# Routing that starts where the attention loop ends, with the packed targets routed last as a token tile of their own

## The chip, the core and the metric

The kernel runs on one core of a Trainium2 chip. The metric is the device time of one execution in microseconds (us); lower is better. Before the change the median of three runs is 975.13 us (973.86 to 975.53).

The engines are named as in the profile: PE is the matrix engine (PEld its weight loads), DVE the vector engine, ACT the activation engine, POOL the general engine, which here issues indirect DMAs (gathers and scatters by row number), and SP the engine that issues the plain DMAs. Each runs its own program in order and meets the others at semaphores.

## The reference

```python
def _L0_gnn_ref(neuron_states, adjacency, Wq, Wk, Wv):
    q = neuron_states @ Wq.T
    k = neuron_states @ Wk.T
    v = neuron_states @ Wv.T
    mask = adjacency.T
    scores = jnp.where(mask, q @ k.T, NEG)
    attn = jax.nn.softmax(scores, axis=1)
    attn = jnp.where(mask, attn, 0.0)
    return attn @ v

def _L0_ffn_ref(x, W_router, W1, b1, W2, b2):
    logits = x_flat @ W_router                       # 4096 x 8
    probs = jax.nn.softmax(logits, axis=-1)
    topk_p, topk_i = jax.lax.top_k(probs, TOP_K)     # TOP_K = 2
    topk_p = topk_p / topk_p.sum(axis=-1, keepdims=True)
    combine = (jax.nn.one_hot(topk_i, E, dtype=x_flat.dtype) * topk_p[..., None]).sum(axis=1)
    for e in range(E):
        h = jax.nn.relu(x_flat @ W1[e] + b1[e])
        y = h @ W2[e] + b2[e]
        out = out + combine[:, e:e + 1] * y
    return out.reshape(B, T, C)
x = x + _L0_gnn_ref(_layernorm(x, axis=-1), adj, Wq, Wk, Wv)
x = x + _L0_ffn_ref(_layernorm(x, axis=-1)[None], W_router, W1, b1, W2, b2)[0]
```

x is 4096 x 256 in float32; the hidden size is 1024 and there are 8 experts. adj is a random 4096 x 4096 boolean matrix with about two neighbours per target. Counted from the reference's input: the highest in-degree is 10, and 82 targets are of the kind that the kernel calls flagged (below).

## The kernel before

The kernel has five stages. **Norm** (to about 47 us): x is loaded, normalised and stored as rows in HBM (`xn_rows`). **Attention loop** (to about 269 us): 32 target tiles of 128. For each, PE turns the adjacency columns into codes, DVE's maximum search names up to K = 5 neighbours per target, POOL gathers their rows, DVE scores them, and ACT and PE weigh and project them into `z_all`. Neighbours are named by groups of eight rows, so a target with more than five neighbours, or with two in one group, is **flagged**: its result isn't complete.

**Packed tile** (269 to 394 us): the flagged targets are packed into a tile of 128 and computed again exactly. `plan_rounds` (L650 to L684) counts them and sets the number of tiles (`packed`) and of rounds (`r`, the highest flagged degree over KR = 8, rounded up). `pack_tile` (L741) makes one-hot matrices on DVE (L750), PE multiplies them with the saved masks (L1149), DVE spreads the bits to 4,096 candidates (L763, L764) and finds the first eight (L765). Each `more_round` (L709) strikes the eight out (L721), searches the next eight (L722), lets POOL gather the eight rows (L469), scores them (L726), and has ACT and PE weigh and project them (L1361 to L1365, L1136, L1141); DVE adds them up (L737). After the rounds `unpack_tile` (L770) puts the results back into the 32 tiles of `z_all`, with one product on PE (L1164) and one merge on DVE (L780) for each.

**Routing** (394 to 515 us): only then, at `attention_done` (L808), 32 token tiles go through in four batches of eight. `measure` (L821) adds z to x and takes mean and variance; ACT normalises into `xg` (L1395), PE transposes (L1192) and makes the router's logits (L1201), ACT copies them (L1403). `route` (L861) finds the two best experts on DVE, PE ranks the tokens of each expert (L1208), and DVE works out the row in `expert_in` for each token. POOL scatters 16 tiles' rows for each batch (L504). `xg` has two buffers: a batch waits until the scatter two batches ahead has landed (`xg_free`, L389). Before its first scatter POOL also splits the first expert's weights into high and low parts (L491, L493). At the end SP writes padding rows behind each expert's last token (L397), eight DMAs of 256 rows.

**Experts** (523 us to the end): for every expert, tiles of 256 of its rows are loaded (L402), sent through both layers on PE (L1238 to L1251), and added to the output by POOL's gathers and scatters (L520, L529).

The order of work is the order in which each engine's program is written out; loops are hardware loops, and the packed part stands under conditions on `packed` and `r`, whose values the engines load from `sched`.

## Time and profile before

| what | us |
|---|---|
| median of three runs | 975.13 |
| the profiled execution | 976.49 |
| its span, first to last instruction | 974.8 |
| norm and attention loop, to the last copy into `z_all` | 269.1 |
| from there to the first expert matmul | 254.1 |
| expert stage, first matmul to the end | 451.6 |

The page gives PE 728.2 us busy (75% of the span), DVE 601.7 (62%), ACT 451.1 (46%), POOL 448.5 (46%). In the page's view of 40 slices PE is at nine tenths or more in the attention loop and in the expert stage, and mostly at one to four tenths in between. A busy share is a mean over stages; the wait that ends last in a stage is read from the timeline, in which each row gives the start, the duration, the engine and line, and in brackets the idle time before it and what ended it.

### The profile page before, as it was taken

To read this page: it belongs to the slowest core of one execution; us is meant where nothing else is said; L and a number is where in the kernel's file an instruction comes from. 1 tells how busy PE (TensorE), PEld (TensorE's weight loads), DVE (VectorE), ACT (ScalarE), POOL (GpSimd) and SP (SyncE) were. 2 spreads that over 40 slices of the span, in tenths; PEclk is the share of its full clock that TensorE was granted. 3 is DMA by queue.
4 is the path that set the end of the run, shared out by engine and by line. 5 is a ranking of instruction groups with operands and counts; after the bars stand their busy time and mean duration, and the time that the engine had idled before them with its cause. 6 is when DMAs were issued, how large, how long until landed. Compare 5 with 4: busy or idle time off the path is not lost.

```text
span 974.8 us, 23481 instructions
## 1 busy us (share of the span) xinstructions
PE 728.2 (75%) x6471; PEld 661.9 (68%) x6473; DVE 601.7 (62%) x2055; ACT 451.1 (46%) x1281; POOL 448.5 (46%) x498
## 2 busy tenths in 40 slices
PE   1569999999841216364405999999999999999994
PEld 1468888888720215264405989989888988899894
DVE  8566666666437246974323768576767676686654
ACT  3545655656500110242303565565555555656663
POOL 2277777777304140537771344334333333333433
PEclk8579999999975658655556999999999999999997
DMA  9855554321000000344551422323332423212121
GB/s 293 265 141 126 129 130 125 99 63 40 18 1 22 4 0 1 130 163 143 183 192 49 142 79 101 107 87 109 102 110 82 129 79 129 63 55 65 51 69 37
DMA packets 88555, 95.37 MB, mean 98 GB/s; under 512 B 10522, under 2 KB 77602, under 8 KB 88380
## 3 DMA queue, kind: packets, MB, share of 16 engines
q1 hardware_dynamic: 69836, 60.40, 21.2%
q0 software_dynamic: 18672, 34.44, 11.2%
q8 instruction: 18, 0.29, 0.1%
q14 instruction: 29, 0.24, 0.1%
HBM read 82.64 MB, written 28.87 MB: 114 GB/s over the span
## 4 chain that ended last, share of the span: by engine, by line
PE 54%; issue 12%; DVE 11%; POOL 8%; DMA 8%; ACT 4%; DVEq 1%; POOLq 1%; SPq 0%; ACTq 0%
PE psE L1249 9%; PE psY L1088 8%; PE psH L1238 5%; PE psH L1240 5%; PE psH L1239 5%; POOL expert_in L504 4%; PE psE L1251 4%; DMA acc<-out,tok_next 4%; PE psQ L1077 3%; PE psQ L1098 3%; PE codes L1051 2%; PE psT L1060 2%; POOL out L529 2%; PE psX L1225 1%; POOL nbr L469 1%
## 5 line engine op out<-in xcount | busy, mean ns | idle before, releaser
L1427 ACT ACTIVATE z_all<-psH,b1T 128x256 f32<-128x256 f32 x296 | 142.7, 482 | 161.6 <-PE psH L1240 161.6
L1249 PE MATMUL psE<-w_parts,h_hi 128*128 128x512 f32 x552 | 209.6, 406 | 3.1 <-DVE h_lo L991 2.4
L459 POOL DMA_INDIRECT nbr<-xn_rows,idx x160 | 164.2, 1026 | 84.0 <-issue 82.2
L991 DVE TENSOR_TENSOR h_lo<-z_all,h_hi 128x256 fp32r<-128x256 f32 x296 | 123.2, 425 | 83.7 <-ACT h_hi L1428 83.5
L1238 PE MATMUL psH<-x_hi,w_hi 128*128 128x256 f32 (+1 forms) x592 | 166.4, 281 | 11.2 <-issue 8.2
L1240 PE MATMUL psH<-x_hi,w_lo 128*128 128x256 f32 (+1 forms) x592 | 166.2, 281 | 0.0
L1239 PE MATMUL psH<-x_lo,w_hi 128*128 128x256 f32 (+1 forms) x592 | 165.9, 280 | 0.0
L1251 PE MATMUL psE<-w_parts,h_lo 128*128 128x256 f32 x552 | 155.0, 281 | 0.0
L1428 ACT ACTIVATE h_hi<-psH,b1T 128x256 fp32r<-128x256 f32 x296 | 142.1, 480 | 0.0
L529 POOL DMA_INDIRECT out<-y_out,tok_now x74 | 79.0, 1068 | 112.1 <-DVE y_out L967 100.8
L1238 PEld LDWEIGHTS psH<-x_hi,w_hi 128*128 128x128 f32 x592 | 112.6, 190 | 22.3 <-issue 14.5
L1249 PEld LDWEIGHTS psE<-w_parts,h_hi 128*128 128x128 f32 x552 | 103.9, 188 | 20.6 <-issue 5.3
L1240 PEld LDWEIGHTS psH<-x_hi,w_lo 128*128 128x128 f32 x592 | 112.7, 190 | 0.0
L1239 PEld LDWEIGHTS psH<-x_lo,w_hi 128*128 128x128 f32 x592 | 112.7, 190 | 0.0
L1251 PEld LDWEIGHTS psE<-w_parts,h_lo 128*128 128x128 f32 x552 | 104.3, 189 | 0.0
L520 POOL DMA_INDIRECT acc<-out,tok_next x74 | 76.9, 1039 | 48.3 <-POOL tok_next L515 33.6
L644 DVE CUSTOM_DVE_ANT_0 prod<-q_sb,nbr 128x256 f32<-128x256 f32 x160 | 58.3, 423 | 61.5 <-ACT q_sb L1336 34.0
L1088 PEld LDWEIGHTS psY<-diag,nbr 128*128 128x128 f32 x640 | 81.3, 201 | 6.9 <-ACT diag L1318 4.9
L1088 PE MATMUL psY<-diag,nbr 128*128 128x128 f32 x640 | 81.2, 285 | 4.8 <-ACT diag L1318 4.8
L504 POOL DMA_INDIRECT expert_in<-xg,pos x64 | 63.7, 995 | 34.0 <-issue 20.9
L525 POOL COPY tok_now<-tok_next 128x2 uint32<-128x2 uint32 x37 | 9.3, 250 | 101.5 <-DMA acc<-out,tok_next 101.5
L1136 PE MATMUL psY<-diag,nbr 128*128 128x128 f32 x64 | 12.6, 387 | 55.4 <-ACT diag L1365 55.4
(290 smaller groups left out, 1288.6 us busy)
## 6 DMA issues: line engine op xcount, KB each, us to landing
adj_in<-in_adj SPq DMA_DIRECT2D x8, 2048.0 KB
w_raw<-in_L_ffn_W SPq DMA_DIRECT2D x16, 1024.0 KB, 5.5
x_in<-expert_in SPq DMA_DIRECT2D x38, 260.0 KB
x_all<-in_x SPq DMA_DIRECT2D x4, 1024.0 KB, 8.9
xn_rows<-z_all SPq DMA_DIRECT2D x4, 1024.0 KB
out<-x_all SPq DMA_DIRECT2D x4, 1024.0 KB
nbr<-xn_rows,idx POOLq DMA_INDIRECT x176, 2.4
expert_in<-pad_row SPq DMA_DIRECT2D x8, 260.0 KB, 3.3
```

The source lines that it names most:

```text
L459: pool.indirect_dma_start(nbr[:, u * K + k, :], None, xn_rows, bass.IndirectOffsetOnAxis(ap=idx[:, u, k:k + 1], axis=0), bounds_check=ROW0 ...
L504: pool.indirect_dma_start(expert_in, bass.IndirectOffsetOnAxis(ap=pos[:, b, c, u:u + 1], axis=0), xg[:, b, u, :], None).then_inc(scattered ...
L529: pool.indirect_dma_start(out, bass.IndirectOffsetOnAxis(ap=tok_now[:, q:q + 1], axis=0), y_out[:, q, :], None, bounds_check=N - 1, oob_is ...
L991: dve.tensor_tensor(h_lo[:, hc, :], h_f[:, hc, :], h_hi[:, hc, :].bitcast(F32), ALU.subtract).then_inc(hl_ready, 1)
L1088: last = pe.matmul(psY[:, c * P:(c + 1) * P], nbr[:, u * K + k, c * P:(c + 1) * P], diag[:, u % 2 * K + k, :], start=(k == 0), stop=(k == ...
L1238: pe.matmul(psH[:, hc % 4, cols], w1_hi[:, b, k, m], x_hi[:, k, cols], start=(k == 0), stop=False)
L1239: pe.matmul(psH[:, hc % 4, cols], w1_hi[:, b, k, m], x_lo[:, k, cols], start=False, stop=False)
L1240: last = pe.matmul(psH[:, hc % 4, cols], w1_lo[:, b, k, m], x_hi[:, k, cols], start=False, stop=(k == CC - 1))
L1249: pe.matmul(psE[:, q, :], h_hi[:, hc, m], w2_parts[:, b, hc].rearrange("p s c -> p (s c)"), start=(hc == 0), stop=False)
L1251: last = pe.matmul(psE[:, q, 0:C], h_lo[:, hc, m], w2_parts[:, b, hc, 0, :], start=False, stop=(hc == HC - 1))
L1427: act.activation(h_f[:, hc, :], psH[:, hc % 4, 0:T], ACT.Relu, bias=b1T[:, e * HC + hc:e * HC + hc + 1])
L1428: act.activation(h_hi[:, hc, :], psH[:, hc % 4, 0:T], ACT.Relu, bias=b1T[:, e * HC + hc:e * HC + hc + 1]).then_inc(hf_ready, 1)
```

## The change

Flagged targets are no longer put back. Their tokens are left out of the routing of the 32 token tiles: `keep` takes them out of the counts, and `hide` adds a million to their row numbers, so that the scatters' bounds check drops them. So routing needs nothing from the packed tile, and starts when the loop ends. The packed tile adds its own x rows (gathered as `xp`), is measured and routed as one more tile of 128 tokens, and is scattered last, behind the tails' padding, which grows from 256 to 384 rows for each expert. A round takes KR = 12 neighbours, as eight and four. `unpack_tile` is gone. The first expert's weights are split by ACT and DVE and no longer by POOL, and they and the second expert's are loaded later. Loops over the four batches and over the first packed tile and round are written out.

The diff, cut to its core:

```diff
-KR = 8
+KR = 12
+TOP = 8
-REGION = N + T
+REGION = N + T + P
+PAD = T + P
@@ sync
-            sp.wait_ge(attention_done, 1)
-            load_weights(0, 0)
-            load_weights(0, 1)
             store_x2(0)
             store_x2(1)
-            load_weights(1, 0)
-            load_weights(1, 1)
...
+            sp.wait_ge(attention_done, 1)
+            load_weights(0, 0)
+            load_weights(0, 1)
             sp.wait_ge(ends_known, 1)
             for e in range(E):
-                sp.dma_start(expert_in[bass.ds(end, T), :]..., pad_row[:].to_broadcast([P, TS, CX])).then_inc(tails_zeroed, 16)
+                sp.dma_start(expert_in[bass.ds(end, PAD), :]..., pad_row[:].to_broadcast([P, PAD // P, CX])).then_inc(tails_zeroed, 16)
...
+            sp.wait_ge(first_out, 48)
...
                 load_tile(before, e * REGION)
+                if isinstance(e, int) and e == 0:
+                    load_weights(1, 0)
+                    load_weights(1, 1)
@@ gpsimd
-            for m in range(2):
-                split_first(m)
+            def scatter_packed(j, rows, done):
+                i, at = which(j)
+                wait_alone(pool, placedp[i], at)
+                wait_alone(pool, xgp_ready[i], at)
+                for c in range(2):
+                    pool.indirect_dma_start(expert_in, ...(ap=pos_p[:, c, :], axis=0), rows[1], None, ...).then_inc(done, 16)
+                pool.indirect_dma_start(out, ...(ap=tok_p[:, i:i + 1], axis=0), rows[0], None, ...).then_inc(done, 16)
+            query_rows_of(0)
+            scatter(0, 0)
+            more_round(0)
+            scatter(1, 1)
+            scatter(2, 0)
+            scatter(3, 1)
...
+            with pool.If(r > 1): ...
+            with pool.If(packed > 1): ...
+            pool.wait_ge(tails_zeroed, E * 16)
+            scatter_packed(0, first_rows, first_out)
@@ vector
                 dve.wait_ge(deg_copied, NT - 2)
+                dve.wait_ge(z_copied, NT)
...
+            plan_rounds()
+            link(dve.tensor_copy(row_end[:, 1], iota_f[:, 1]))
+            measure(0, 0)
+            then_who, k_who = names(0)
+            measure(1, 1)
+            route(0, 0)
+            spread(then_who, k_who)
+            ask(0)
+            route(1, 1)
+            measure(2, 0)
+            measure(3, 1)
+            route(2, 0)
+            score_more(0, 0)
+            route(3, 1)
+            collect(0)
+            packed = dve.value_load(...)
+            r = dve.value_load(...)
+            with dve.If(r > 1): ...
+            measure_packed(0, first_rows)
+            with dve.If(packed > 1): ...
+            dve.drain().then_inc(attention_done, 1)
+            dve.tensor_copy(plan[:, 2], row_end[0:1, 1]).then_inc(ends_known, 1)
+            route_packed(0, first_rows)
...
+            for c in range(SPLITS):
+                dve.wait_ge(w_hi, c + 1)
+                dve.tensor_tensor(lo, raw, hi.bitcast(F32), ALU.subtract).then_inc(w_split, 1)
@@ tensor
+            pack_tile(0)
+            logits(0, 0)
+            query_packed(0)
+            ranks_of(0)
+            logits(1, 1)
+            ranks_of(1)
+            logits(2, 0)
+            ranks_of(2)
+            logits(3, 1)
+            ranks_of(3)
+            more_round(0)
...
+            route_packed(0, first_rows)
@@ scalar
+            route(0, 0)
+            query_packed(0)
+            route(1, 1)
+            route(2, 0)
+            route(3, 1)
+            more_round(0)
...
+            deviation_packed(0)
...
+            route_packed(0, first_rows)
+            for m in range(2):
+                act.wait_ge(w_raw[m], 16)
+                for c in range(SPLITS // 2):
+                    act.copy(hi, raw).then_inc(w_hi, 1)
```

`names`, `spread` and `ask` are the former `pack_tile` and the first half of a round; `score_more` and `collect` are the second half. `measure_packed` and `route_packed` are the same steps as `measure` and `route` on one tile. Three places show how the change moves instructions.

POOL before, from the end of the weight split (L493) to the routing's loop of scatters (L504); the rounds' gathers (L469) stand ahead of all of this:

```order
L491 CAST w_parts<-w_raw 128x2x256
L493 TENSOR_TENSOR w_parts<-w_raw,w_parts 128x2x256
L506 UNCONDITIONAL_BRANCH
L506 ISA
L322 ISA
L504 DMA expert_in<-xg,pos 34816x260 x16
```

POOL after, from the packed tile's rows (L510, L512) over the scatters (L521) and the round's gathers (L504) to the loads of `packed` and `r`:

```order
L510 DMA xt<-xn_rows,who_u 128x256
L512 DMA xp<-in_x,who_u 128x256
L521 DMA expert_in<-late,pos 35840x260 x16
L504 DMA nbr<-xn_rows,idx_more 128x256 x12
L521 DMA expert_in<-late,pos 35840x260 x48
L542 TENSOR_LOAD sched
```

The twelve gathers now stand between the first batch's scatter and the other three, and the weight split is gone from POOL (`late` is the memory in which `xg` lies).

DVE before, the end of `pack_tile` and the start of the first round, all of it ahead of any routing:

```order
L764 TENSOR_TENSOR adj_in<-adj_in,code_u 128x4096
L322 REGISTER_ALU
L765 MAX top<-adj_in 128x8
L322 REGISTER_ALU
L766 TENSOR_SCALAR tile<-lane_f,who 128x32
```

DVE after, where the same passes over the candidates (L739 to L760) stand, between the first batch's `route` (L990 is its last row) and the second's (L983 is its first):

```order
L990 TENSOR_TENSOR pos<-posq,hide 128x16
L735 TENSOR_SCALAR bits_u<-codes 128x512
L737 TENSOR_SCALAR adj_even<-bits_u 128x512 x8
L739 TENSOR_TENSOR adj_even<-adj_even,code_u 128x4096
L740 MAX top<-adj_even 128x8
L741 MEMSET z_in 128x256
L742 MEMSET run 128x1
L743 MEMSET run 128x1
L755 TENSOR_SCALAR idx_more<-top 128x8
L756 TENSOR_SCALAR off_more<-top 128x8
L758 CAST run<-top 128x1
L759 SCALAR_TENSOR_TENSOR adj_even<-adj_even,run 128x4096
```

They moved from before the routing to a point at which POOL has the first batch's scatters to issue.

SP after, from the first weights to the first padding DMAs (before, the weights stood ahead of the x stores and the second expert's too):

```order
L416 DMA z_all<-in_L_ffn_b 128x2048
L407 DMA w_raw<-in_L_ffn_W 128x2x1024
L407 DMA w_raw<-in_L_ffn_W 128x8x256
L423 TENSOR_LOAD plan
L423 ISA x2
L424 ISA
L424 DMA expert_in<-pad_row 128x3x260
```

The padding DMAs now stand directly behind two megabytes of weights.

## Rows read from the trace of the kernel before

**Rows 1.** Windows: us; busy of PE, PEld, DVE, ACT, POOL; clock, DMA share, GB/s.

```profile
429.00:515.00 86.00, 29.69 (x141) 27.84 (x140) 35.05 (x161) 18.76 (x45) 63.69 (x64) 0.50 0.47 161
523.00:974.80 451.80, 426.19 (x3028) 395.71 (x3028) 301.86 (x852) 262.94 (x668) 173.81 (x222) 0.98 0.27 87
```

**Rows 2.** Timeline: start, us, engine, line, what, [idle before]; loop end, plan.

```profile
261.70 0.24 DVE L661 TENSOR_SCALAR prod<-vals_all 128x160 f32<-128x160 f32 x1
264.02 0.18 DVE L671 TENSOR_SCALAR keep<-flag 128x32 f32<-128x32 f32 x1
268.75 0.37 ACT L1356 COPY z_all<-psQ 128x256 f32<-128x256 f32 x1 [1.22 <-PE psQ L1098]
274.30 0.18 DVE L749 CAST rank<-rank 128x32 bf16<-128x32 f32 x1 [2.73 <-issue]
```

**Rows 3.** Timeline, packing of the tile and its query.

```profile
274.63 4.43 DVE L750 TENSOR_TENSOR adj_in<-lane,rank 128x4096 bf16<-128x4096 bf16 x1 [0.15 <-DVE rank L749]
280.44 9.45 PE L1149 MATMUL codes<-masks_all,adj_in 128*128 128x512 bf16 x31 [0.24 <-issue]
295.44 0.66 PE L1153 MATMUL psT<-ident,xt 128*128 128x128 f32 x2 [5.55 <-DMA xt<-xn_rows,who_u]
296.21 2.29 DVE L764 TENSOR_TENSOR adj_in<-adj_in,code_u 128x4096 f16<-128x4096 uint16 x1
298.92 0.37 ACT L1373 COPY q_sb<-psQ 128x256 f32<-128x256 f32 x1 [2.31 <-PE psQ L1157]
```

**Rows 4.** Timeline, the first of the two rounds of eight.

```profile
304.98 4.49 DVE L721 SCALAR_TENSOR_TENSOR adj_in<-adj_in,run 128x4096 f16<-128x4096 f16 x1 [0.17 <-DVE off L720]
305.29 5.05 POOL L469 DMA_INDIRECT nbr<-xn_rows,idx  x1 [11.96 <-DVE idx L718]
310.64 1.00 POOL L469 DMA_INDIRECT nbr<-xn_rows,idx  x1 [0.30 <-issue]
326.04 2.44 ACT L1365 ACTIVATE diag<-ident,p 128x128 f32<-128x128 f32 x8
328.63 6.12 PE L1136 MATMUL psY<-diag,nbr 128*128 128x128 f32 x32 [29.83 <-ACT diag L1365]
336.63 0.48 DVE L737 SCALAR_TENSOR_TENSOR z_in<-z_in,run,psQ 128x256 f32<-128x256 f32 x1 [10.04 <-PE psQ L1141]
```

**Rows 5.** Timeline, routing of batches of eight token tiles.

```profile
394.51 1.28 ACT L1390 ACT_TABLE_LOAD   x1 [25.52 <-DVEq L808]
445.79 0.88 DVE L826 SCALAR_TENSOR_TENSOR x_all<-z_all,rl,x_all 128x256 f32<-128x256 f32 x2
452.31 0.17 DVE L843 TENSOR_SCALAR rs<-mv 128x8 f32<-128x8 f32 x1
452.33 1.59 ACT L1395 ACTIVATE xg<-x_all,rs 128x256 f32 x3 [15.01 <-SPq L389]
463.33 0.21 ACT L1403 COPY lg<-psL 128x64 f32<-128x64 f32 x1 [1.14 <-PE psL L1201]
484.24 0.20 DVE L871 COPY xg<-tok_i 128x8 int32<-128x8 int32 x1 [12.04 <-ACT lg L1403]
491.15 0.20 DVE L897 CAST pos<-posq 128x16 uint32<-128x16 f32 x1
```

**Rows 6.** Timeline, POOL's scatters and the start of the expert stage.

```profile
449.32 1.27 POOL L504 DMA_INDIRECT expert_in<-xg,pos  x1 [0.30 <-issue]
512.85 0.97 POOL L504 DMA_INDIRECT expert_in<-xg,pos  x1 [0.31 <-issue]
517.28 0.39 SPq L402 DMA_DIRECT2D x_in<-expert_in  x1
523.18 0.55 PE L1238 MATMUL psH<-x_hi,w_hi 128*128 128x256 f32 x1 [1.84 <-DVE x_lo L945]
```

**Rows 7.** Windows, as rows 1: weights alone, then pad rows beside scatters.

```profile
396.00:400.00 4.00, 0.00 (x0) 0.00 (x0) 3.93 (x15) 0.00 (x0) 0.70 (x1) 0.79 0.96 374
494.00:504.00 10.00, 0.00 (x0) 0.00 (x0) 1.81 (x9) 0.00 (x0) 7.56 (x9) 0.50 0.88 297
```

More of the change, by code:

```diff
@@ L61 @@
 MAX_TILES = 2 * N // T + E
-REGION = N + T
+REGION = N + T + P
+PAD = T + P
+HIDE = 1e6
 SW = 512
@@ new lines, in one_hots @@
+            def one_hots(j):
+                then, k = steps(hot_step, j * HOT)
+                then(dve.tensor_copy(rank16[:], rank[:]))
+                for c in range(4):
+                    w = slice(c * XL, (c + 1) * XL)
+                    dve.tensor_tensor(oh_in[:, w], lane16[:].unsqueeze(1).to_broadcast([P, XL, P]),
+                                      rank16[:, w].unsqueeze(2).to_broadcast([P, XL, P]), ALU.is_equal).then_inc(in_ready, 1)
+                then(dve.tensor_scalar(rank[:], rank[:], -float(P), None, ALU.add))
+                assert k[0] == HOT
@@ new lines, in spread @@
+            def spread(then, k):
+                then(dve.tensor_scalar(bits_u[:], codes[:, 0, :], 2.0, None, ALU.mult))
+                for b in range(BITS):
+                    ins = dve.tensor_scalar(codes_in[:, b], bits_u[:], b, 1, ALU.logical_shift_right, ALU.bitwise_and)
+                then(ins)
+                then(dve.tensor_tensor(codes_in.bitcast(F16), codes_in, code_u[:].bitcast(F16), ALU.mult))
+                then(dve.max(top[:, 0, :], choice))
+                dve.memset(z_in[:], 0.0)
+                dve.memset(run[:, 0:1], NEG)
+                then(dve.memset(run[:, 1:2], 0.0))
+                dve.drain()
+                assert k[0] == WHO, k[0]
@@ L898, in route @@
+                dve.drain().then_inc(extras_ready, 1)
+                dve.wait_ge(rank_ps, q + 1)
+                place(QT, psR[:, 1], psR[:, 0], cnt, cand, oh, z, posq, then)
+                dve.tensor_tensor(pos[:, b], posq[:], hide[:, w].unsqueeze(1).to_broadcast([P, 2, QT]), ALU.add).then_inc(placed, 1)
                 assert k[0] == ROUTE, k[0]
+            dve.sem_inc(routep_step[1], ROUTEP)
+            plan_rounds()
+            dve.wait_ge(consts_step, 6)
+            link(dve.tensor_copy(row_end[:, 1], iota_f[:, 1]))
@@ new lines, in _ @@
+            measure_packed(0, first_rows)
+            with dve.If(packed > 1):
+                with dve.Fori(1, packed) as j:
+                    before = dve.value_load(sched[0:1, 2, bass.ds(j, 1)], min_val=1, max_val=NT * N // KR + 2)
+                    one_hots(j)
+                    spread(*names(j))
+                    ask(before)
+                    score_more(j, before)
+                    collect(before)
+                    with dve.If(r > 1):
+                        with dve.Fori(1, r) as i:
+                            more_round(j, before + i)
+                    measure_packed(j, more_rows_out)
+                    route_packed(j, more_rows_out)
+                    wait_alone(dve, more_out, j * 48)
@@ L1209, in route, with route_packed @@
                 pe.matmul(psR[:, 1], ones[:], both, start=True, stop=True).then_inc(rank_ps, 1)
-            with pe.Fori(0, NT // QT // 2) as i:
-                route(i * 2, 0)
-                route(i * 2 + 1, 1)
+            def route_packed(j, rows):
+                i, at = which(j)
+                wait_alone(pe, xgp_ready[i], at)
+                for k in range(CC):
+                    last = pe.transpose(psXT[0][:, k * P:(k + 1) * P], rows[1][:, k * P:(k + 1) * P], ident[:])
+                last.then_inc(xgp_ps[i], 1)
+                wait_alone(pe, xgTp_ready[i], at)
+                for k in range(CC):
+                    last = pe.matmul(psL[:, 0:E], xgT[:, 0, k * P:(k + 1) * P], wr[:, k, :], start=(k == 0), stop=(k == CC - 1))
+                last.then_inc(lgp_ps[i], 1)
+                wait_alone(pe, ohp_ready[i], at)
+                pe.matmul(psR[:, 0, 0:E], tri[:], oh_p[:, 2].rearrange("p t e -> p (t e)"), start=True, stop=True)
+                pe.matmul(psR[:, 1, 0:E], ones[:], oh_p[:, 2].rearrange("p t e -> p (t e)"), start=True, stop=True).then_inc(rankp_ps[i], 1)
```

598 lines of the change are left out of this document (332 added, 266 removed).

## The prediction

> **What bounds the kernel now.** I read the windows by stage first. The expert stage is PE's: 426 of 451.8 us busy at a granted clock of 0.98 [rows 1]. The change leaves its work as it is: every expert still gets the same tokens, since a packed target is counted once, only later. Between the loop's last copy (269.12) [rows 2] and the first expert matmul (523.18) [rows 6] lie 254 us in which no engine is full. In the routing stretch POOL is the busiest, with 64 us of scatters in 86, and PE's granted clock there is 0.50, the lower level of 1.2 GHz [rows 1]. So this middle is a chain of waits, and I follow the chain of the new order step by step, with durations from the timeline of before.
>
> **The change, step by step.** The profiled execution is the base: 974.8 us of span in 976.49; the median is 1.4 lower.
>
> *Start.* `plan_rounds` began at 261.70; it now waits for the last copy into `z_all`, so it begins at 269.2 [rows 2]. Eleven steps up to L671 took 2.5 us, about 0.23 each [rows 2]; five more steps make 3.7, and `based`, `rank` and its copy 0.8: 273.7. The one-hots are the same 4.43 us in four pieces [rows 3], to 278.1, and the rest of the plan some 2.4: 280.5. PE's packing product of 9.45 us [rows 3] runs beside DVE from 278.5 to 288.3. It is hidden by the first `measure`: 6.5 us from L826 to L843 [rows 5], then a square root on ACT and seven small steps, some 1.9 by the 0.23 above: 288.9. Were that cover gone, only `names` would wait, under a microsecond now.
>
> *First batch.* ACT and PE take 11.2 us from the first `xg` to the copied logits [rows 5]: 300.3. ACT then does the packed query, 3.9 us from its transposes to L1373's end [rows 3], and only then the square root for which DVE's second `measure` waits: 304.2, and norms at 306.1. This is a wait that the change adds: DVE idles some 7 us with `route(0)` queued behind it. `route(0)` is 7.1 us (L871 to L897) [rows 5], with the new `keep` product and drain 7.5: rows placed at 313.6.
>
> *POOL is now the chain.* Its program order is scatter 0, twelve gathers, scatters 1, 2, 3. A scatter costs 0.97 and 0.31 of issue [rows 6], so 16 cost 20.5 us. Directly behind `route(0)` DVE runs `spread` and `ask`, now beside these scatters. In the trace of before a gather issued while L721 ran took 5.05 us where its neighbour took 1.00; it ended just behind that 4.49 us pass [rows 4]. So I charge 4.05 for L759 (the same pass) and 1.9 for L739 (2.29 us before) [rows 3]. Scatter 0 ends at 313.9 + 20.5 + 6.0 = 340.4.
>
> The Trainium skill (SBUF — State Buffer, Who interferes with whom) says that a DVE operation with two SBUF inputs holds up only a GpSimd instruction that reads SBUF, and infers that descriptor generation, which writes, is not held up by it. The 5.05 us row is against that inference, and so is its twin in the second round. By that page of the Trainium skill the sum would be 6 us lower; the row decides.
>
> Twelve gathers at 1.30 [rows 4] are 15.6, and `measure` beside them lengthens some by the 0.3 us by which L504's 449.32 row is longer than its normal [rows 6], say 1.5 in all: 357.5. Scatter 1, whose rows are placed by about 342 (DVE: `spread` and `ask` some 21 us behind 313.6, `route(1)` 7.5), takes 20.8 with its wait: 378.3. The fourth batch needs its buffer, so it waits until scatter 1 has landed: 3.0 us from the start of the last scatter to ACT's next activation (449.32 to 452.33) [rows 5, 6], then 11.2: logits of batch 3 at 391.2. Scatters 2 and 3 follow at 378 and 399 and end near 420; they end before the packed path below, so they cost nothing.
>
> *The round.* ACT loads a table, 1.28 us [rows 5], does two exponentials, 0.7, and twelve diagonals, 3.7 from eight in 2.44 [rows 4]: 396.9. PE's 48 products by the 6.12 us of 32 [rows 4] are 9.2 (8 if the clock rises to 2.4 GHz in them): 406.1. From there to the added sum 2.4 (L1136's end at 334.75 to L737's end at 337.11) [rows 4]: 408.5. Then DVE loads `packed` and `r` and jumps over two bodies not taken. The nearest row is the 2.73 us of idle ahead of L749, three loads with their branches [rows 2]; I take 2.7 for the first place, 0.9 for the second, and 4.0 for `measure_packed` (twelve steps of 0.23, one pass of 256, the square root's trip): `attention_done` at 416.2. The second round of before, 33 us, is gone: the highest in-degree of the input is 10, over 8 and under 12. So is the unpacking.
>
> *The tail.* SP's queue holds the four x stores and the second bias ahead of the weights; the last of them goes out when scatter 1 has landed or the fourth norms are known, some 30 us earlier, so it delays nothing. SP now issues two weight loads (2.1 MB), and behind them eight padding DMAs of 400 KB (3.2 MB); POOL's last scatters wait for the latter. Weights alone ran at 374 GB/s, padding with scatters beside it at 297 [rows 7], so 5.3 MB take 14.2 to 17.8 us; I take 16, and 2 for issue and landing: 434.2. The tile's own path (normalise, transpose, logits: 3.7; DVE's 21 steps with PE's ranks: 7) ends at 426, so the padding is late by 8 us. Three scatters, the last issued 2.7 behind, and 4.4 from the last scatter's start to SP's load, 5.9 from there to the first expert matmul [rows 6]: 434.2 + 2.7 + 4.4 + 5.9 = 447.2. ACT's high parts follow the loads; DVE's low parts (eight of about 0.7, behind 18 planning steps) end near 436, hidden by this wait; without it they would set the start at some 444. The second expert's weights are loaded behind the first tile, some 6 us for 2.1 MB at 374 GB/s, and are wanted only in the first tile's steps from 3 us on; I cost that at nothing, at most 3.
>
> *Sum.* 523.2 - 447.2 = 76.0 us less, so 976.5 - 76 = 900.5 in the profiled execution, 899 by the median. I say **900 us**.
>
> **Rivals.** *POOL isn't held up, or the padding is early.* Without the 6.0 of lock 894; with the DMA at 374 GB/s and its landing under the tile's path 892; both 886. For it: DVE's passes may fall between issues. Against: the two 5 us gathers. The inference of the Trainium skill (SBUF — State Buffer) named above leads to this case.
>
> *More is late than I add up.* Each of DVE's, ACT's and PE's jumps costs the 2.73 us of L749's row on the path (three more of 1.8 each, 5.4), the padding runs at 200 GB/s (10 us more), or the 8 bit passes of `spread` and the issues hold each other up. That gives 910 to 920. For it: long written-out programs with bodies that are jumped over. The Trainium skill (Runtime: NRT & Kernel Launch, Instruction fetch mechanics) says that a taken branch out of the fetched window waits for a fetch; that speaks against this change, whose DVE jumps over 54 and 214 rows. No row here separates it from the loads in the 2.73 us.
>
> *Two rounds remain.* With a degree above 12, a second round of twelve costs some 10 (search), 15.6 (gathers), and 20 behind them: 946. The input excludes it.
>
> *Slower.* POOL is the chain, so the lock could decide alone: if every issue beside DVE work took the 5.05 us of the held gather, 4.05 more each, the gain of 76 us would be gone at 19 such issues, and with all 28 of scatter 0 and the gathers the time would be 900 + 26 x 4.05 = 1005. For it: that row. Against: DVE's order has just two such long passes there; the other two-input passes are 0.5 us or less, and L504 beside them took 1.27.
>
> **How the numbers follow.** Forecast 900 (890 to 909): 0.57. Earlier POOL or padding (884 to 892): 0.20. Later (909 to 922): 0.18. Two rounds 0.01, slower 0.03, the rest below or between. The range 885 to 918 leaves out about 2 in 10. A measurement of this kernel can tell 0.2%, 2 us, from no change. Faster 0.96, same 0.01, slower 0.03.
>
> **What would show it.** In the new trace: the first scatter at about 314; scatters of about 5 us beside L759, and no others so long; twelve gathers from 340; ACT's fourth batch beginning just when scatter 1 has landed, near 381; the last padding landed some 18 us behind `attention_done` and POOL's last three scatters right behind it; the first expert matmul near 447; and 451.6 us from there to the end. It would be wrong if the expert stage grew, if DVE rather than POOL held scatter 1, or if the round ran twice.

## The result

The changed kernel takes 897.07 us, the median of three runs (893.15 to 898.54), against 975.13; the ratio is 0.919, interval 0.915 to 0.924. A second measurement of five runs gave 0.9197 (0.9181 to 0.9212); it is the base of the experiments below. The forecast was 900 us, with a range of 885 to 918.

The profiled execution of after is the shortest of the three, 893.15 us with a span of 891.4. Its attention loop ends at 266.36, 2.8 us earlier than before's, so I count from there. Windows of after, with the columns of [rows 1]: POOL's scatters, the wait behind them, and the expert stage.

```profile
308.90:412.80 103.90, 41.08 (x204) 37.81 (x202) 61.45 (x230) 26.07 (x67) 80.85 (x76) 0.53 0.36 121
412.80:440.70 27.90, 1.08 (x4) 0.71 (x4) 10.59 (x38) 6.00 (x10) 3.01 (x4) 0.50 0.74 238
440.70:891.40 450.70, 425.50 (x3028) 395.03 (x3028) 301.89 (x852) 262.75 (x668) 172.01 (x222) 0.98 0.28 89
```

The expert stage is as it was [rows 1]: 450.7 us, PE 425.5 of it busy, clock 0.98. The middle, from the loop's end to the first expert matmul, fell from 254.1 us to 174.4. Of the 83.3 us between the two profiled executions 79.7 lie there. POOL is busy for 80.9 of the 103.9 us of the first window; nearly all of the rest is the 0.30 us of issue between its 76 instructions.

The timeline of after up to the first batch of scatters answers [rows 2 to 4]: start, us, engine, line, and in brackets the idle time before it and what ended it.

```profile
265.99 0.37 ACT L1509 COPY z_all<-psQ 128x256 f32<-128x256 f32 x1 [1.22 <-PE psQ L1229]
...
299.39 0.20 DVE L968 RECIPROCAL rs<-rs 128x8 f32<-128x8 f32 x1 [5.28 <-ACT rs L1544]
...
308.92 1.01 POOL L521 DMA_INDIRECT expert_in<-late,pos  x1 [18.24 <-DVE pos L990]
...
310.68 2.29 DVE L739 TENSOR_TENSOR adj_even<-adj_even,code_u 128x4096 f16<-128x4096 uint16 x1
...
311.61 2.21 POOL L521 DMA_INDIRECT expert_in<-late,pos  x1 [0.30 <-issue]
...
313.01 4.43 DVE L740 MAX8 top<-adj_even 128x8 f16<-128x4096 f16 x1
...
318.31 4.49 DVE L759 SCALAR_TENSOR_TENSOR adj_even<-adj_even,run 128x4096 f16<-128x4096 f16 x1
319.21 4.42 POOL L521 DMA_INDIRECT expert_in<-late,pos  x1 [0.30 <-issue]
322.83 4.43 DVE L760 MAX8 top<-adj_even 128x8 f16<-128x4096 f16 x1
323.94 0.98 POOL L521 DMA_INDIRECT expert_in<-late,pos  x1 [0.31 <-issue]
```

DVE stands 5.28 us for ACT's second square root, and the first scatter starts 42.6 us behind the loop's end. Of POOL's scatters two are long, 2.21 and 4.42 us; both start while L739 or L759 runs and end 0.8 us behind its end (312.97 and 322.80). Beside the two MAX8 passes, which last as long as L759 but read one tile, the scatters are short, as the one of 0.98.

From the fourth batch to the first expert matmul, in answer to [rows 5 and 6], the timeline reads:

```profile
373.29 1.58 ACT L1549 ACTIVATE late<-x_all,rs 128x256 f32<-128x256 f32 x3 [18.90 <-SPq L413]
...
389.98 7.11 PE L1267 MATMUL psY<-diag,nbr 128*128 128x128 f32 x48 [0.73 <-ACT diag L1518]
...
398.80 0.48 DVE L795 SCALAR_TENSOR_TENSOR z_in<-z_in,run,psQ 128x256 f32<-128x256 f32 x1 [6.70 <-PE psQ L1272]
...
401.46 0.15 DVE L803 TENSOR_SCALAR run<-run 128x1 f32<-128x1 f32 x1 [2.18 <-issue]
...
408.11 1.34 SPq L407 DMA_DIRECT2D w_raw<-in_L_ffn_W  x2
408.17 0.16 DVE L1037 CAST plan<-row_end 1x8 int32<-1x8 f32 x1 [3.39 <-issue]
...
410.77 11.98 SPq L424 DMA_DIRECT2D expert_in<-pad_row  x8
...
414.04 0.23 DVE L832 TENSOR_SCALAR pos_p<-posq_p,who_hide 128x2 uint32<-128x2 f32 x1
...
429.40 0.97 POOL L529 DMA_INDIRECT expert_in<-z_all,pos_p  x1 [16.68 <-DMA expert_in<-pad_row]
...
435.00 0.39 SPq L429 DMA_DIRECT2D x_in<-expert_in  x1
...
440.74 0.55 PE L1391 MATMUL psH<-x_hi,w_hi 128*128 128x256 f32 x1 [1.74 <-DVE x_lo L1076]
```

ACT waits 18.90 us for the buffer of the fourth batch (SP's L413 gives it free when the second batch of scatters has landed). The round follows: diagonals, 48 products in 7.11 us, the added sum at 399.28. DVE then shows two idle times with no releaser, 2.18 us ahead of `measure_packed` (L803) and 3.39 ahead of L1037, where `attention_done` lies. The tile's own path ends at 414.27 (L832). POOL's last three scatters start 15 us later, at 429.40, and wait for the padding. Windows of after from the weights' issue to the padding's landing (DMA share and GB/s are the last two columns):

```profile
408.20:411.00 2.80, 0.00 (x0) 0.00 (x0) 2.39 (x18) 0.00 (x0) 2.19 (x3) 0.50 0.68 136
411.00:423.00 12.00, 1.02 (x4) 0.92 (x4) 9.80 (x39) 4.35 (x8) 1.42 (x2) 0.50 1.06 355
423.00:429.40 6.40, 0.00 (x0) 0.00 (x0) 0.65 (x2) 0.00 (x0) 0.00 (x0) 0.50 0.68 205
```

### The profile page after: what moved, and what is told of

The parts are those of the page before. It is cut to its first block, busy times and chain, and to the rows that moved or that the text cites. A ratio compares the mean times of both kernels' runs of the same rounds, so it can differ in the third digit from the quotient of the medians.

```text
span 891.4 us, 22902 instructions
## 1 busy us (share of the span) xinstructions
PE 704.7 (79%) x6398; PEld 640.0 (72%) x6399; DVE 574.5 (64%) x2054; ACT 455.6 (51%) x1286; POOL 428.0 (48%) x482
## 4 chain that ended last, share of the span: by engine, by line
PE 32%; issue 7%; DMA 6%; DVE 3%; POOL 2%; SPq 1%; DVEq 1%; ACT 1%; POOLq 0%; ACTq 0%
PE psE L1402 10%; PE psH L1391 5%; PE psH L1393 5%; PE psH L1392 5%; PE psE L1404 5%; DMA acc<-out,tok_next 4%; POOL out L576 2%; PE psX L1378 2%; SPq L423 1%; DMA expert_in<-pad_row 1%; DVE y_out L1098 1%; DVE h_lo L1122 1%; DMA out<-y_out,tok_now 1%; SPq L424 0%; DVE w_parts L1109 0%
## 5 line engine op out<-in xcount | busy, mean ns | idle before, releaser
L493 POOL DMA_INDIRECT nbr<-xn_rows,idx x160 | 164.6, 1029 | 83.8 <-issue 81.6
L1391 PE MATMUL psH<-x_hi,w_hi 128*128 128x256 f32 (+1 forms) x592 | 166.2, 281 | 10.7 <-issue 6.1
L521 POOL DMA_INDIRECT expert_in<-late,pos x64 | 67.6, 1056 | 37.5 <-issue 19.3
L1219 PE MATMUL psY<-diag,nbr 128*128 128x128 f32 x640 | 80.3, 282 | 5.0 <-ACT diag L1471 5.0
L1208 PE MATMUL psQ<-wqk,xT 128*128 128x256 f32 x128 | 38.1, 422 | 17.7 <-ACT xT L1482 17.7
```

Of the source, the lines that this page charges most:

```text
L493: pool.indirect_dma_start(nbr[:, u * K + k, :], None, xn_rows, bass.IndirectOffsetOnAxis(ap=idx[:, u, k:k + 1], axis=0), bounds_check=ROW0 ...
L1219: last = pe.matmul(psY[:, c * P:(c + 1) * P], nbr[:, u * K + k, c * P:(c + 1) * P], diag[:, u % 2 * K + k, :], start=(k == 0), stop=(k == ...
L1391: pe.matmul(psH[:, hc % 4, cols], w1_hi[:, b, k, m], x_hi[:, k, cols], start=(k == 0), stop=False)
```

## Experiments

Each run edits the changed kernel and was measured beside the kernel before on the same chip. "Saved" is the difference of its ratio from 0.9197, times 975 us; not all runs shared a chip with the base `again`, so differences of a microsecond or two are read together with the landmarks. The last two columns are from its profile, in us behind the loop's end.

| run | ratio (interval) | saved, us | last three scatters start | first expert matmul |
|---|---|---|---|---|
| again | 0.9197 (0.9181 to 0.9212) | 0 | 164.2 | 175.5 |
| round_first | 0.9481 (0.9465 to 0.9496) | -27.7 | 190.9 | 202.2 |
| kr9 | 0.9627 (0.9609 to 0.9645) | -41.9 | 205.6 | 217.1 |
| in_eight | 0.9139 (0.9124 to 0.9153) | 5.7 | 158.1 | 169.6 |
| measure_later | 0.9137 (0.9122 to 0.9151) | 5.9 | 158.5 | 169.9 |
| no_bodies | 0.9168 (0.9149 to 0.9187) | 2.8 | 161.5 | 172.8 |
| weights_behind | 0.9163 (0.9149 to 0.9176) | 3.3 | 158.9 | 172.6 |
| pads_early | 0.9057 (0.9044 to 0.9070) | 13.7 | 151.5 | 162.9 |
| all3 | 0.8999 (0.8987 to 0.9012) | 19.3 | 144.8 | 156.2 |
| best | 0.8989 (0.8976 to 0.9002) | 20.3 | 144.7 | 155.1 |
| best2 | 0.8958 (0.8936 to 0.8980) | 23.3 | 140.1 | 150.7 |

> The changed kernel once more, unedited, as the base for the three runs beside it: ratio to the kernel before 0.915 to 0.924. Its landmarks should repeat: loop end 266 to 269, first scatter 42.5 us behind the loop's end, POOL busy without a gap from there for 104 us, first expert matmul 174 to 175 us behind the loop's end.

It repeated: first scatter 43.4 us behind the loop's end, first expert matmul 175.5.

**Where do the 78 us come from?** Two runs undo a part of the change. `round_first` takes back the overlap: the round of twelve comes ahead of the routing on every engine.

```diff
@@ vector
-            measure(0, 0)
-            then_who, k_who = names(0)
-            measure(1, 1)
-            route(0, 0)
-            spread(then_who, k_who)
-            ask(0)
+            spread(*names(0))
+            ask(0)
+            score_more(0, 0)
+            collect(0)
+            measure(0, 0)
+            measure(1, 1)
+            route(0, 0)
...
@@ gpsimd
-            scatter(0, 0)
             more_round(0)
+            scatter(0, 0)
...
```

> The round of twelve is put back ahead of the routing on every engine (spread, ask, gathers, scores and products first, then the four batches); nothing else is changed, so this is the new program without its overlap. Theory (POOL's 64 scatters, and not the round, are the longest chain of the middle, and the overlap hides only what doesn't stand on POOL): measure(0) starts some 60 us later, but the twelve gathers (16.9 us) and the held scatters (4.7 us) leave the scatter chain, and the round at the end (13 us) leaves attention_done's path; the last three scatters come some 29 us later than in the new kernel: about 926 us, ratio 0.95. Rival (the overlap is worth the whole length of the round): 55 to 60 us later, about 955 us, ratio 0.98.

The timeline of this run: the round's sum, the first scatter, the first of the last three.

```profile
336.17 0.48 DVE L795 SCALAR_TENSOR_TENSOR z_in<-z_in,run,psQ 128x256 f32<-128x256 f32 x1 [12.15 <-PE psQ L1271]
...
365.96 1.01 POOL L521 DMA_INDIRECT expert_in<-late,pos  x1 [46.57 <-DVE pos L990]
...
460.11 0.97 POOL L529 DMA_INDIRECT expert_in<-z_all,pos_p  x1 [9.15 <-DMA expert_in<-pad_row]
```

The round's sum is there at 336.65 and the first scatter at 365.96, 53 us later than in the changed kernel. The end is only 27.7 us later. So the theory holds, 29 us against 55 to 60: starting the routing at once is worth 28 us, not the length of the round. The first scatter loses 53 us, but the twelve gathers (16.9 us) and the held scatters (4.7) have left POOL's chain, and the wait for the padding is 9.15 us instead of 16.98 in `again`.

No run takes the other 50 us apart, but the rows of before account for them. The timeline of before gives the sum of its second round:

```profile
370.38 0.48 DVE L737 SCALAR_TENSOR_TENSOR z_in<-z_in,run,psQ 128x256 f32<-128x256 f32 x1 [10.39 <-PE psQ L1141]
```

From the loop's end to the first round's sum it is 68 us in before [rows 4] and 67 in `round_first`. Then before spends 34 us on its second round and 23 on the unpacking, until 394, and `round_first` nothing. From there to the first expert matmul it is 129 us in before and 135 in `round_first`, which routes one more tile. POOL's split of the weights, gone too, wasn't in the way of the scatters: it ended at 416.10, and the first scatter of before waited for ACT until 429.23.

`kr9` takes back the single round: nine neighbours, so two rounds for a degree of 10.

```diff
-KR = 12
+KR = 9
```

> A round takes nine neighbours instead of twelve (eight and one), so the highest degree of 10 needs two rounds. Theory (a second round stands outside of all cover: it begins when the first is collected, and its gathers wait behind the last scatter on POOL): strike, search and first names 10 us, nine gathers 12 us from POOL's end of scatters at 412, scores, exponentials and diagonals some 9, 36 products 7, three more: attention_done 38 to 44 us later, the first round 4 us shorter on POOL; about 932 to 938 us, ratio 0.96. Rival (the second round is hidden under the padding wait and the remaining scatters as the first is): under 15 us, ratio below 0.935.

The timeline between the two rounds' sums:

```profile
396.03 0.48 DVE L795 SCALAR_TENSOR_TENSOR z_in<-z_in,run,psQ 128x256 f32<-128x256 f32 x1 [5.09 <-PE psQ L1272]
...
398.72 4.49 DVE L767 SCALAR_TENSOR_TENSOR adj_even<-adj_even,run 128x4096 f16<-128x4096 f16 x1
399.08 4.97 POOL L521 DMA_INDIRECT expert_in<-late,pos  x1 [0.30 <-issue]
...
408.23 4.48 DVE L759 SCALAR_TENSOR_TENSOR adj_even<-adj_even,run 128x4096 f16<-128x4096 f16 x1
409.47 4.09 POOL L521 DMA_INDIRECT expert_in<-late,pos  x1 [0.30 <-issue]
...
447.31 0.48 DVE L795 SCALAR_TENSOR_TENSOR z_in<-z_in,run,psQ 128x256 f32<-128x256 f32 x1 [10.67 <-PE psQ L1272]
```

From the first sum (396.51) to the second (447.79) 51.3 us go by, `attention_done` comes 43.7 us later than in after, and the net loss is 41.9 us: a second round stands outside of all cover. The reason is only half mine. DVE's four passes (4.49, 4.43, 4.48, 4.43 us) take until 417.3, as long as POOL's last scatters, and two of those are held again, for 4.97 and 4.09 us, by the passes with two inputs.

**Is POOL held, and is it the chain?** `in_eight` cuts L739 and L759 into eight instructions each.

```diff
-                then(dve.tensor_tensor(codes_in.bitcast(F16), codes_in, code_u[:].bitcast(F16), ALU.mult))
+                for b in range(BITS):
+                    ins = dve.tensor_tensor(codes_in[:, b].bitcast(F16), codes_in[:, b], code_u[:, b].bitcast(F16), ALU.mult)
+                then(ins)
...
-                then(dve.scalar_tensor_tensor(choice, choice, run[:, 5:6], choice, ALU.is_lt, ALU.mult))
+                for b in range(BITS):
+                    part = codes_in[:, b].bitcast(F16)
+                    ins = dve.scalar_tensor_tensor(part, part, run[:, 5:6], part, ALU.is_lt, ALU.mult)
+                then(ins)
```

> The two long passes of DVE over the candidates (2.29 and 4.49 us, both with two inputs) are written as eight pieces each, the same elements in all. Theory (a scatter issued while one such instruction runs is held until that instruction ends): the held scatters shrink from 4.42 and 2.21 us to 1.6 us or less each, POOL's chain is 3.5 to 4.5 us shorter from there on, and so is the time: ratio about 0.915. Rival 1 (the passes hold POOL for their whole length, however they are cut, because the pieces follow each other without a gap): one scatter of 4 to 5 us remains and the time stays within 1 us. Rival 2 (cut or not, POOL isn't the chain at this place): scatters shrink, time unchanged.

The timeline around the second pass:

```profile
321.07 5.39 DVE L763 SCALAR_TENSOR_TENSOR adj_even<-adj_even,run 128x512 f16<-128x512 f16 x8
321.65 1.00 POOL L521 DMA_INDIRECT expert_in<-late,pos  x1 [0.30 <-issue]
322.96 1.02 POOL L521 DMA_INDIRECT expert_in<-late,pos  x1 [0.30 <-issue]
```

The eight pieces take longer in all, 5.39 us instead of 4.49, but the scatters beside them take 1.02 at most. No scatter of the first batch is held any more, the gathers start 4.6 us earlier, and the time falls by 5.7 us, a little more than expected. So a scatter is held by the one instruction that runs, until that ends, and both rivals fall. What it is in L739 and L759 that holds isn't separated: they read two tiles, and they also write 4,096 values a row, where MAX8 writes eight. The Trainium skill (SBUF — State Buffer, Who interferes with whom) infers that an operation like L739, with two SBUF inputs, takes only the shared read interface and so doesn't hold up descriptor generation; the rows say that it holds up these scatters. That an operation with at most one SBUF input, outside the two-port modes, doesn't contend, as the same section has it, agrees with the MAX8 rows (4.43 us beside a scatter of 0.98).

`measure_later` puts the second batch's measure behind the first batch's route on DVE.

```diff
             measure(0, 0)
             then_who, k_who = names(0)
-            measure(1, 1)
             route(0, 0)
+            measure(1, 1)
             spread(then_who, k_who)
```

> DVE's measure of the second batch is moved behind the first batch's route, so that route(0) doesn't stand behind the 5.28 us wait for ACT's second square root. Theory (POOL's chain of scatters sets everything from its first scatter on): the first scatter comes 4 to 5 us earlier (38 us behind the loop's end instead of 42.5) and every later landmark moves by as much; time 4 to 5 us less, ratio about 0.915. Rival (DVE or ACT becomes the chain instead: the second batch's normalising starts some 11 us later and its rows aren't placed when POOL has done the twelve gathers): the first scatter moves, the second batch of scatters doesn't, and the time stays within 2 us.

The first scatter came 38.3 us behind the loop's end instead of 43.4, the last three scatters 5.7 us earlier, the end 5.9. What is gained ahead of POOL's first scatter arrives at the end whole, so the rival falls; in this kernel POOL is the chain from there on.

**What does DVE's idle 3.39 us cost?** `no_bodies` leaves out DVE's two bodies for more rounds and more packed tiles, which this input never enters.

```diff
             collect(0)
             packed = dve.value_load(sched[0:1, 0, 0:1], min_val=0, max_val=NT)
             r = dve.value_load(sched[0:1, 1, 0:1], min_val=1, max_val=N // KR + 2)
-            with dve.If(r > 1): ...
             measure_packed(0, first_rows)
-            with dve.If(packed > 1): ...
             dve.drain().then_inc(attention_done, 1)
```

> On DVE alone the two conditional bodies are left out, which this input never enters (more than one round, more than one packed tile); the loads of their two values stay. Theory (the 3.39 us of idle ahead of attention_done is DVE's jump over the second body): that idle falls to 0.5 us or less, the 2.18 us ahead of measure_packed to some 1.5, and attention_done, weights, padding, last scatters and the end all come 3 to 4 us earlier: ratio about 0.916. Rival (the idle is the drain and the trip through its semaphore): it stays above 2.5 us, time within 1 us.

The timeline: the idle times ahead of `measure_packed` and of `attention_done`, then the last scatters.

```profile
403.66 0.15 DVE L803 TENSOR_SCALAR run<-run 128x1 f32<-128x1 f32 x1 [1.70 <-issue]
...
407.21 0.16 DVE L1020 CAST plan<-row_end 1x8 int32<-1x8 f32 x1 [0.23 <-DVE rs_p L817]
...
429.12 0.97 POOL L529 DMA_INDIRECT expert_in<-z_all,pos_p  x1 [14.19 <-DMA expert_in<-pad_row]
```

The 3.39 us became 0.23, the 2.18 became 1.70, and the time fell by 2.8 us; the intervals overlap a little, but the last three scatters also start 2.7 us earlier. Jumping over the long body costs DVE 3.2 us, over the short one 0.5; the drain isn't what costs. The Trainium skill (Runtime: NRT & Kernel Launch, Instruction fetch mechanics) says that a taken branch to a target that isn't in the fetched window waits for a fetch. That the long body costs more than the short one is in keeping with it, but the run shows the time, not its cause.

**Why is the padding late?** `weights_behind` exchanges weights and padding in SP's queue.

```diff
             sp.wait_ge(attention_done, 1)
-            load_weights(0, 0)
-            load_weights(0, 1)
             sp.wait_ge(ends_known, 1)
             for e in range(E): ...
+            load_weights(0, 0)
+            load_weights(0, 1)
```

> The eight padding DMAs are issued ahead of the first expert's two weight loads, both still behind attention_done. Theory by bytes (the padding is late because 2.1 MB of weights are ahead of it in the same engines): the padding lands 5.7 us earlier (2.1 MB at 374 GB/s), POOL's last three scatters start 5 to 6 us earlier, while the weights land some 11 us later and DVE's low parts end about 434 us; time 4 to 6 us less at most. Rival (the padding goes at the pace at which SP issues it, 1.5 us each with its row number loaded ahead, as it did in the run with early padding, where no weights were ahead): the last scatters start only 2 to 3 us earlier, the low parts come level with them, and the time changes by 0 to -3 us, or rises by some if the weights are last.

The timeline: padding, weights, the first and third of the last scatters, and the first tile's load.

```profile
412.47 10.45 SPq L421 DMA_DIRECT2D expert_in<-pad_row  x8
...
422.96 1.31 SPq L407 DMA_DIRECT2D w_raw<-in_L_ffn_W  x2
426.88 0.97 POOL L528 DMA_INDIRECT expert_in<-z_all,pos_p  x1 [11.90 <-DMA expert_in<-pad_row]
...
429.44 0.97 POOL L530 DMA_INDIRECT out<-z_all,tok_p  x1 [0.30 <-issue]
...
434.74 0.37 SPq L428 DMA_DIRECT2D x_in<-expert_in  x1
```

The padding landed 5.3 us earlier, as the theory by bytes says: 14.4 us from its first issue to the last scatters, 18.6 in after. But nearly half of the gain was lost at once: from the third scatter's start to the tile's load it takes 5.3 us, with the weights still being loaded, instead of 3.0, and the time fell by 3.3 us, less than the 4 to 6 of the theory. The rival's 2 to 3 us for the scatters fell, but its point isn't settled: SP still issues for 10.45 us (11.98 in after), and since the engines are busy for 0.87 of that time, this run can't tell whether SP or they set the pace.

`pads_early` lets the padding go as soon as the fourth batch is routed; for more packed tiles, which don't occur here, it is written once more at the end.

```diff
@@ sync
-            sp.wait_ge(attention_done, 1)
-            load_weights(0, 0)
-            load_weights(0, 1)
-            sp.wait_ge(ends_known, 1)
-            for e in range(E): ...
+            pad_tails(ends_known, 2, tails_zeroed)
+            sp.wait_ge(rounds_known, 1)
+            packed = sp.value_load(sched[0:1, 0, 0:1], min_val=0, max_val=NT)
+            sp.wait_ge(attention_done, 1)
+            load_weights(0, 0)
+            load_weights(0, 1)
+            with sp.If(packed > 1):
+                pad_tails(ends_again, 4, tails_again)
@@ vector
             route(3, 1)
+            dve.tensor_copy(plan[:, 2], row_end[0:1, 1]).then_inc(ends_known, 1)
             collect(0)
...
```

> The padding is written as soon as the fourth batch is routed, some 16 us ahead of attention_done; the weights no longer stand ahead of it. Theory (the 16.7 us that POOL waits ahead of its last three scatters are this padding and nothing else): the wait goes, next comes POOL's own chain (fourth scatter batch ends 146 us behind the loop's end, two loads and two jumps behind that), so the last three scatters start some 149 us behind the loop's end instead of 163, and the time falls by 13 to 15 us, ratio about 0.905. Rival 1 (bytes: 3.2 MB beside POOL's scatters slow each of them): scatters of 1.3 us or more between 125 and 140 us behind the loop's end, gain under 8 us. Rival 2 (the weights' splits take over as the last wait): POOL's scatters start as early as in the theory, but PE's first expert matmul waits for DVE's low parts, gain 8 to 11 us.

The timeline: padding, the end of the tile's own path, the first of the last three scatters.

```profile
395.15 11.95 SPq L421 DMA_DIRECT2D expert_in<-pad_row  x8
...
418.47 0.23 DVE L839 TENSOR_SCALAR pos_p<-posq_p,who_hide 128x2 uint32<-128x2 f32 x1
...
419.62 0.97 POOL L534 DMA_INDIRECT expert_in<-z_all,pos_p  x1 [4.59 <-issue]
```

The wait is gone and the time 13.7 us less; scatters beside the padding stay at 0.97, so rival 1 falls, and the last scatters and the first expert matmul both come 12.6 us earlier, so rival 2 falls too. The theory had POOL's own chain as the next wait, and that was wrong. The 4.59 us that are left ahead of L534 are marked as issue. I had put them down to POOL's two loads and two jumps, but L839, the last step of the tile's own path, ends 0.9 us ahead of L534, and the first scatter of all stands at the same distance from the rows it waits for (308.04 to 308.92 in after). It is that path, not the jumps; `all3` below bears this out.

**Do the gains add up?** `all3` is `pads_early`, `measure_later` and `in_eight` together.

> The early padding, the later second measure and the passes in eight pieces together. Theory (the three act on one chain, one behind the other: POOL's first scatter, its held scatters, and the wait behind its last): the gains measured alone, 13.6, 5.6 and 5.8 us, add up to 25; ratio 0.893 to 0.896, about 872 us. Rival (with POOL's chain 11 us shorter, another comes level: DVE's jumps and the tile's own path, or the split of the weights): 5 us or more of the sum are missing, ratio 0.899 or more.

The timeline: the first scatter of the third batch, the end of the tile's own path, and the first of the last three.

```profile
372.28 1.11 POOL L526 DMA_INDIRECT expert_in<-late,pos  x1 [6.85 <-DVE pos L1002]
...
411.60 0.45 DVE L844 TENSOR_SCALAR pos_p<-posq_p,who_hide 128x2 uint32<-128x2 f32 x1
...
413.64 0.97 POOL L534 DMA_INDIRECT expert_in<-z_all,pos_p  x1 [0.30 <-issue]
```

19.3 us of 25.3: the rival is right that 6 us are missing. The place is another one first: POOL waits 6.85 us ahead of the third batch, because DVE reaches that batch late. But the rival's tile path is all but level too: it ends at 412.05, and with the 0.9 us from above L534 couldn't have started more than 0.7 us earlier. And L534 stands only 0.30 us behind the fourth batch's last scatter, although POOL's two loads and jumps lie between them: on POOL they cost nothing that shows.

`best` is `all3` with an attack on just those jumps (one condition around both bodies on POOL, DVE's loads ahead of `score_more`), and it lets the first tile's load wait for two scatters instead of three. Against `all3`, cut:

```diff
-            sp.wait_ge(first_out, 48)
+            sp.wait_ge(first_in, 32)
@@ gpsimd
+            with pool.If(packed + r > 2):
                 with pool.If(r > 1): ...
                 with pool.If(packed > 1): ...
@@ vector
             route(2, 0)
+            packed = dve.value_load(...)
+            r = dve.value_load(...)
             score_more(0, 0)
...
```

> As the run before it, and the first expert tile's load waits for two of the last three scatters instead of all three (the third writes the output), POOL has one condition around both of its conditional bodies, so it jumps once, and DVE loads packed and r ahead of score_more, where it waits anyway. Theory: 1.28 us from the third scatter, about 2 us less of the 4.59 us idle ahead of POOL's last scatters and 1 to 2 us on DVE's path, which lies within 1 us of POOL's; 2.5 to 4 us less than the run before, ratio 0.890 to 0.892. Rival (DVE's path with its 3.4 us jump is the later one): 1.3 us less and no more.

It gained 1.0 us, within the intervals, instead of 2.5 to 4. The last scatters start where they did and the first expert matmul comes 1.1 us earlier, which is about the third scatter's 1.28. POOL's chain still ended last: the tile's own path now ends 4.1 us ahead of L534, so nothing done to DVE's path or to POOL's jumps could be seen. The rival's number came, but not for its reason. `best2` goes for the 6.85 us. Against `best`, where `norms` now stands for the last seven steps of `measure`:

```diff
-            route(0, 0)
-            measure(1, 1)
+            norms = measure(1, 1)
+            route(0, 0)
+            norms()
```

> As the run `best`, with the second batch's measure cut in two on DVE: adding z, means and variances ahead of the first batch's route, where DVE waits 8.9 us for the logits, and only the seven small steps behind the square root after it. Theory (in `best` POOL's chain has one gap left, 6.85 us ahead of the third batch's scatters, because DVE reaches the third batch late; the fourth batch waits for a buffer and doesn't move): the gap goes to 0.4 us or less, POOL ends 6 us earlier, but the tile's own path, which hangs on the fourth batch, stays, so the last three scatters start 3 to 3.5 us earlier: ratio 0.895 to 0.896, some 3 us less than `best`. Rival 1 (POOL alone decides): 6 to 7 us less, ratio 0.892. Rival 2 (the split of the weights is level already): under 1.5 us.

The timeline of POOL's first scatter of the third batch, the end of the tile's own path, and the first of the last three:

```profile
365.39 0.97 POOL L526 DMA_INDIRECT expert_in<-late,pos  x1 [0.48 <-issue]
...
407.92 0.23 DVE L846 TENSOR_SCALAR pos_p<-posq_p,who_hide 128x2 uint32<-128x2 f32 x1
...
409.08 0.97 POOL L534 DMA_INDIRECT expert_in<-z_all,pos_p  x1 [2.74 <-issue]
```

The gap is 0.48 us, and the tile's own path is the last wait again (L846 ends 0.9 us ahead of L534). By the ratios it is 3.0 us less, as the theory had it, but the intervals of the two runs overlap (0.8976 to 0.9002 and 0.8936 to 0.8980), and the last scatters start 4.6 us earlier instead of 3 to 3.5: the tile's path, which was to stay, came 1.4 us earlier too. This kernel takes 871.38 us, median of five, 0.8958 of the kernel before and, by the ratios, 23.3 us less than the changed one.

## Why the prediction was right, and where it wasn't

Its chain is the chain of the new trace: the plan, the first batch, POOL's scatters, the buffer of the fourth batch, the round, the padding, the last scatters. Every wait that it named is there. Its terms, in us (places behind the loop's end, or lengths):

| step | predicted | measured |
|---|---|---|
| norms of the first batch | 19.8 | 19.9 |
| logits of the first batch | 31.2 | 29.7 |
| DVE's wait for the second square root | some 7 | 5.28 |
| rows of the first batch placed | 44.5 | 41.7 |
| scatters held by L739 and L759 | 1.9 + 4.05 | 1.2 + 3.45 |
| first scatter to first gather, length | 26.5 | 25.2 |
| twelve gathers, length | 17.1 | 16.9 |
| fourth batch starts on ACT | 110.9 | 106.9 |
| 48 products, length | 9.2 (8) | 7.1 |
| two jumps | 2.7 + 0.9 | 2.18 + 3.39 |
| `attention_done` | 147.1 | 141.7 |
| from there to the last three scatters | 18.0 | 21.3 |
| their last start to SP's load | 4.4 | 3.0 |
| load to the first expert matmul | 5.9 | 5.7 |
| first expert matmul | 178.1 | 174.4 |
| expert stage, length | 451.6 | 450.7 |

- *Too long up to `attention_done`, by 5.4 us.* I took PE's steps from slower stretches: the logits from the routing at a clock of 0.50, the lower of its two levels (1.2 GHz), and the products from 32 at a mean of 0.61. In after the first batch's logits ran at a mean of 0.73, right behind the packing product, and the 48 products at 0.78; they are 1.5 and 2.1 us shorter. The held scatters are 1.3 shorter. The DVE wait is 1.7 shorter, mostly because the logits ahead of it are. The windows are the 32 products of before, then the logits and the 48 products of after:

```profile
328.60:334.80 6.20, 6.12 (x32) 5.96 (x32) 0.00 (x0) 0.00 (x0) 0.00 (x0) 0.61 0.00 0
...
286.30:296.10 9.80, 8.74 (x50) 7.73 (x50) 7.60 (x35) 6.71 (x17) 2.09 (x2) 0.73 0.45 144
...
389.90:397.20 7.30, 7.11 (x48) 6.92 (x48) 1.96 (x10) 0.10 (x2) 5.65 (x6) 0.78 0.30 107
```

- *The second jump* was the step that I sized worst: 0.9 predicted, 3.39 measured, and `no_bodies` shows that it is the jump. The rival "more is late" had it at 2.73.
- *The padding* is 3.3 us later than predicted, counted from `attention_done`. I priced all 5.3 MB at the rates of [rows 7]. Those hold for 12 us in the middle (355 GB/s), but the first 2.8 us, in which SP issues the weights and loads the first row number, run at 136 GB/s, and the last 6.4 us at 205. The padding is late by 15 us instead of 8, since the tile's own path was also shorter: it ended 6.2 us behind `attention_done`, where the prediction's two parts (3.7 and 7) add up to 10.7 and it wrote 426, some 10.
- *Two errors cancelled in part,* -5.4 and +3.3, and the step from the last scatter to SP's load took another 1.4 off; the middle came out 3.7 us too long, nearer than its largest part. That much is luck. The sum, 900.5, was for the profiled execution, and that took 893.15; 2.8 of the difference are the early end of its attention loop, which in the profiles of all the runs above ends between 267.6 and 269.5. So the distance between 900 and 897 says little about the sum.
- *The rivals.* That POOL isn't held fell in `in_eight`. Two rounds don't occur; `kr9` prices a second one, of nine, at 42 us (46 predicted for one of twelve). The slower case, every issue held for 4 us, fell: beside DVE's short operations no scatter or gather of after took over 1.3 us.
- *"They end before the packed path below, so they cost nothing"*, said of the last two batches of scatters, held by a narrow margin: the last one of after ends at 412.72, the tile's own path at 414.27. With the padding early the path comes last in `pads_early`, the scatters in `all3`.

## What to carry to other kernels

An overlap is worth what lies off the longest chain: count the work of the engine that becomes the chain first, here 64 scatters, and move whatever delays its first instruction or holds one. Look at what a queue carries at the point where the last wait ends, and issue there early what depends on little. A gain measured alone doesn't add to another once a third chain is level, so sum up again after each.

## What was not expected of the hardware

- A scatter that starts while one of DVE's long passes with two SBUF inputs runs is held until 0.8 us behind the pass's end (4.42 us beside 4.49), as [rows 4] had shown for a gather; new is that the same work in eight instructions holds none (1.02 at most), at 0.9 us more of DVE's time.
- A jump over an untaken body cost DVE 3.2 us for the long body and 0.5 for the short one, while on POOL two of them left 0.30 us between two scatters.
- SP issued eight padding DMAs, each with its row number loaded ahead, at 1.3 to 1.5 us each, with or without other transfers ahead of them; the DMA engines were busy for 0.87 or more of that time, so it isn't settled which of the two sets this pace.
